# Null-key attention: scores from float32r parts in three passes, two heads on the two row halves of the array

**Profile.** One profiled execution on the slowest core, in us unless ns is written; L12 is line 12 of the kernel. 1 busy time (PEld: TensorE's weight loads), 2 busy tenths in 40 slices (PEclk: granted clock), 3 DMA queues, 4 the chain that ended last, 5 costly groups with the idle time before them and its releaser, 6 DMA issues.

```text
span 1354.4 us, 18006 instructions
## 1 busy us (share of the span) xinstructions
PE 1155.1 (85%) x6098; PEld 807.3 (60%) x6098; DVE 808.1 (60%) x1922; ACT 681.6 (50%) x1623; POOL 525.6 (39%) x670
## 2 busy tenths in 40 slices
PE   4468699999828999887989999968999799999767
PEld 2236477777612444655667777745777567676655
DVE  8744588888768772477667776664111344444454
ACT  2223377666511555365757877752433365655121
POOL 8200467777750000043647666672000243344110
PEclk7577699999965997889889999986999899999979
DMA  4311000000012230120000000314000100000000
GB/s 158 110 48 54 0 1 1 0 1 1 0 52 66 99 98 2 36 90 0 1 1 1 0 1 1 125 52 172 1 0 1 64 0 1 1 1 1 1 1 16
DMA packets 24540, 42.73 MB, mean 32 GB/s; under 512 B 3424, under 2 KB 22144, under 8 KB 23168
## 3 DMA queue, kind: packets, MB, share of 16 engines
q1 hardware_dynamic: 24448, 41.58, 8.7%
HBM read 36.95 MB, written 4.46 MB: 31 GB/s over the span
## 4 chain that ended last, share of the span: by engine, by line
PE 67%; DVE 16%; ACT 8%; POOL 3%; issue 3%; DMA 1%; SPq 1%; DVEq 0%; ACTq 0%; POOLq 0%
PE psum L1410 7%; PE psum L1031 5%; PE psum L1021 5%; PE psum L770 4%; PE psum L1991 4%; PE psum L780 4%; ACT region_d L1476 3%; PE psum L336 3%; PE psum L298 3%; PE psum L309 3%; PE psum L2029 2%; PE psum L1397 2%; PE psum L1979 2%; PE psum L1974 2%; PE psum L2005 2%
## 5 line engine op out<-in xcount | busy, mean ns | idle before, releaser
L1410 PE MATMUL psum<-gated_parts 128*128 128x512 f32 x768 | 198.5, 413 | 16.7 <-DVE region_d L1581 15.8
L1410 PEld LDWEIGHTS psum<-gated_parts 128*128 128x128 f32 x768 | 142.6, 193 | 68.7 <-DVE region_d L1581 33.3
L1650 POOL TENSOR_TENSOR region_d<-region_d 128x256 f32<-128x256 f32 x128 | 102.5, 801 | 119.2 <-DVE region_d L1581 117.8
L132 POOL TENSOR_TENSOR rstd<-var_eps,minus_half 128x4 f32<-128x4 f32 x16 | 16.3, 1024 | 324.1 <-DVE var_eps L92 322.0
L1106 ACT ACTIVATE rounds_work<-psum,region_c 128x512 f32<-128x512 f32 x128 | 87.0, 689 | 60.9 <-PE psum L1021 60.9
L1269 POOL TENSOR_TENSOR parts<-rounds_work,parts 128x512 fp32r<-128x512 f32 x64 | 108.9, 1722 | 0.0
L1172 DVE TENSOR_TENSOR parts<-rounds_work,parts 128x512 fp32r<-128x512 f32 x64 | 84.8, 1362 | 27.4 <-POOL parts L1266 27.4
L2102 DVE TENSOR_REDUCE work_behind<-psum 128x2 f32<-128x514 f32 x64 | 44.4, 694 | 91.3 <-PE psum L1991 90.7
L1031 PE MATMUL psum<-parts,split 128*128 128x512 f32 x384 | 98.1, 405 | 0.0
L1476 ACT ACTIVATE region_d<-psum,gated_work 128x128 f32<-128x128 f32 x256 | 75.1, 439 | 45.0 <-issue 26.2
L1581 DVE SCALAR_TENSOR_TENSOR region_d<-psum,ctx,region_d 128x128 f32<-128x128 f32 x256 | 71.7, 343 | 43.1 <-ACT region_d L1476 39.6
(11 more groups left out here) (374 smaller groups left out, 2411.7 us busy)
## 6 DMA issues: line engine op xcount, KB each, us to landing
region_a<-in_l1v SPq DMA_DIRECT2D x1, 4096.0 KB, 12.9
work_behind<-in_l1o SPq DMA_DIRECT2D x1, 4096.0 KB, 12.1
region_a<-in_l2f SPq DMA_DIRECT2D x1, 4096.0 KB, 13.3
work_behind<-in_l3f_small SPq DMA_DIRECT2D x1, 4096.0 KB, 19.7
region_a<-in_l3f SPq DMA_DIRECT2D x1, 2080.0 KB, 8.1
region_c<-in_l0f SPq DMA_DIRECT2D x1, 2076.0 KB, 12.2
region_c<-in_l3x SPq DMA_DIRECT2D x1, 2048.0 KB, 7.9
front_work<-q_parts SPq DMA_DIRECT2D x24, 64.0 KB
```

The source lines that it names most:

```text
L1410: ins = pe.matmul(bank[2 * (n % 2) + c], src[a][:, t * P:(t + 1) * P], weights[b][:, piece(c)], start=m == 0, stop=m == len(PASSES) - 1)
L1650: pool.tensor_tensor(tile[:, 0:2, :], tile[:, 0:2, :], tile[:, 2:4, :], ALU.add).then_inc(k.pool_chain, 1)
```

**Starting point.**

| | us |
|---|---|
| time, median of 3 | 1356.1 (1355.16 to 1358.35) |
| the profiled execution | 1356.21 |
| its span | 1354.4 |
| its mean granted TensorE clock | 0.902 |
| PE busy in the span | 1155.1 (85%) |
| DVE, ACT, POOL busy in the span | 808.1, 681.6, 525.6 |
| score matmuls, first to last start | 1071.4 to 1254.7 |

**Task.**

```python
q = split_heads(x @ Wq)                     # 16 heads of 64, x after a layer norm
k, v = split(context @ Wkv, 2)
k = concatenate((null_k, k)); v = concatenate((null_v, v))     # 257 keys
sim = einsum('bhid,bhjd->bhij', q * 64 ** -0.5, k)
attn = softmax(sim)
out = einsum('bhij,bhjd->bhid', attn, v)
x = x + layer_norm(out.reshape(b, n, 1024) @ Wout)
```

**Modification.** The q and k of each pair are kept as two float32r parts, a high part (the rounded value, written by ScalarE) and a low part (what is left, written by VectorE in 32 new operations of 512 columns, which read the PSUM bank of the projection after ScalarE). q is no longer kept twice with zeros. A score is the sum of three float32r matmuls (high by high, high by low, low by high) into one PSUM bank. Each uses only the 64 rows of its head; those of the two heads lie on the two halves of the array's rows, write to different banks, and are given in turns. There are 12 of them per step, of 258 columns (the null key stands twice), where there were 4 of 257. The scores of both items of the next step are given together, ahead of this step's two turns, and wait for both exponentials of this step. Projections wait for VectorE's low parts where they take over a bank. Two of the eight output tiles move to the space of the context.

```diff
--- before
+++ after
@@ -1898,17 +1898,19 @@
     PAIRS, DH = 8, 64
     NK = S + 1
     ITEMS = 2 * B
     CHUNKS = ("q", "k", "q", "k", "v", "v")
     MADE_IN = ((0, 1), (2, 3), (4,), (5,))
-    k.carve_from(REGION_B)
-    q = [[k.carve(F32, T) for _ in range(2)] for _ in range(2)]
-    kT = [k.carve(F32, B, NK) for _ in range(2)]
+    parts = k.null_parts
+    q_part = [[parts[:, (2 * i + a) * T:(2 * i + a + 1) * T] for a in range(2)] for i in range(2)]
+    NK2 = NK + 1
+    k_part = [[parts[:, 4 * T + (2 * i + a) * B * NK2:4 * T + (2 * i + a + 1) * B * NK2].rearrange("p (b n) -> p b n", b=B)
+               for a in range(2)] for i in range(2)]
+    PASSES = ((0, 0), (0, 1), (1, 0))
+    scale = float(DH) ** -0.5
+    k.carve_from(0)
     V = [k.carve(F32, NT, P) for _ in range(2)]
     mark = k.carve_mark()
     PR = [k.carve(F32, TPB, NK) for _ in range(4)]
@@ -1922,7 +1924,9 @@
     free_a = k.region["A"][:, L3F_WORDS:]
     in_a = free_a.shape[1] // T
     oT = [free_a[:, p * T:(p + 1) * T] for p in range(in_a)]
-    oT += [k.carve(F32, T) for _ in range(PAIRS - in_a)]
+    free_ctx = k.ctx_sb[:, :, :].rearrange("p t c -> p (t c)")
+    oT += [free_ctx[:, i * T:(i + 1) * T] for i in range(2)]
+    oT += [k.carve(F32, T) for _ in range(PAIRS - in_a - 2)]
     EN = k.carve(F32, NT, 2 * PAIRS)
     NVW = k.carve(F32, D)
     NM, den, rec = (k.carve(F32, 4, TPB) for _ in range(3))
@@ -1937,6 +1941,7 @@
     nvw_sb = sem("nvw_sb")
     proj_psum = sem("proj_psum")
     proj_sb = sem("proj_sb")
+    proj_low = k.count("packed_rest", 4 * PAIRS)
     score_psum = sem("score_psum")
     max_ready = sem("max_ready")
     exp_ready = sem("exp_ready")
@@ -1967,6 +1972,9 @@
             cols, dst = slice(p * P, (p + 1) * P), bank[6 + n % 2]
             if n >= 2:
                 pe.wait_ge(proj_sb, n - 1)
+                before, chunk = divmod(n - 2, len(CHUNKS))
+                if chunk < 4:
+                    pe.wait_ge(*proj_low.at(4 * before + chunk + 1))
             if what == "q":
                 ins = pe.matmul(dst, W("q")[:, cols], k.xnT[:, h * HALF:(h + 1) * HALF], start=True, stop=True)
             elif what == "k":
@@ -1980,17 +1988,24 @@
                                         W("v")[:, c, cols], start=c == 0, stop=c == 1)
             ins.then_inc(proj_psum, 1)
 
-        def scores(g):
-            p, b, j = g // ITEMS, g % ITEMS // 2, g % 2
-            if j == 0 and b % 2 == 0:
+        def scores(p, b):
+
+            g = ITEMS * p + 2 * b
+            if b % 2 == 0:
                 pe.wait_ge(proj_sb, len(CHUNKS) * p + b + 2)
+                pe.wait_ge(*proj_low.at(4 * p + b + 2))
             if g >= 2:
-                pe.wait_ge(exp_ready, g - 1)
+                pe.wait_ge(exp_ready, g)
             for t in range(TPB):
                 tt = b * TPB + t
-                ins = pe.matmul(bank[2 * (g % 2) + t][:, 0:NK], q[p % 2][j][:, tt * P:(tt + 1) * P],
-                                kT[p % 2][:, b, :], start=True, stop=True)
-            ins.then_inc(score_psum, 1)
+                for n, (c, d) in enumerate(PASSES):
+                    for j in range(2):
+                        rows = slice(j * DH, (j + 1) * DH)
+                        ins = pe.matmul(bank[2 * j + t][:, 0:NK2], q_part[p % 2][c][rows, tt * P:(tt + 1) * P],
+                                        k_part[p % 2][d][rows, b, :], start=n == 0, stop=n == len(PASSES) - 1,
+                                        tile_position=(j * DH, 0))
+                        if t == TPB - 1 and n == len(PASSES) - 1:
+                            ins.then_inc(score_psum, 1)
 
         def turn(g):
 
@@ -2008,15 +2023,14 @@
 
         for c in range(len(CHUNKS)):
             project(0, c)
-        pe.wait_ge(null_ready, 1)
-        scores(0)
-        scores(1)
+        pe.wait_ge(null_ready, 4)
+        scores(0, 0)
         for p in range(PAIRS):
             for b in range(B):
                 g = ITEMS * p + 2 * b
+                if g + 2 < ITEMS * PAIRS:
+                    scores(*divmod(B * p + b + 1, B))
                 for i in range(2):
-                    if g + i + 2 < ITEMS * PAIRS:
-                        scores(g + i + 2)
                     turn(g + i)
                 if p + 1 < PAIRS:
                     for c in MADE_IN[b]:
@@ -2063,11 +2077,9 @@
             src = bank[6 + n % 2]
             act.wait_ge(proj_psum, n + 1)
             if what == "q":
-                for j in range(2):
-
-                    ins = act.activation(q[p % 2][j][:, h * HALF:(h + 1) * HALF], src, ACT.Copy, scale=W("half")[:, j:j + 1])
+                ins = act.activation(q_part[p % 2][0][:, h * HALF:(h + 1) * HALF], src, ACT.Copy, scale=scale)
             elif what == "k":
-                ins = act.activation(kT[p % 2][:, 2 * h:2 * h + 2, 0:S], src.rearrange("p (b n) -> p b n", b=2), ACT.Copy)
+                ins = act.activation(k_part[p % 2][0][:, 2 * h:2 * h + 2, 0:S], src.rearrange("p (b n) -> p b n", b=2), ACT.Copy)
             else:
                 ins = act.activation(V[p % 2][:, 4 * h:4 * h + 4, :], src.rearrange("p (t n) -> p t n", t=4), ACT.Copy)
             ins.then_inc(proj_sb, 1)
@@ -2114,6 +2126,22 @@
                 dve.wait_ge(av_psum, g // 2 - 1)
             dve.tensor_copy(PT[g % 4].rearrange("p a n -> p (a n)"), bank[4 + g % 2]).then_inc(pt_sb, 1)
 
+        def low_projections(p, c):
+            n, h = len(CHUNKS) * p + c, c // 2
+            src = bank[6 + n % 2]
+            dve.wait_ge(proj_sb, n + 1)
+            if CHUNKS[c] == "q":
+                cols = slice(h * HALF, (h + 1) * HALF)
+                ins = dve.scalar_tensor_tensor(out=q_part[p % 2][1][:, cols], in0=src, scalar=scale,
+                                               in1=q_part[p % 2][0][:, cols].bitcast(F32), op0=ALU.mult, op1=ALU.subtract)
+            else:
+                high = k_part[p % 2][0][:, 2 * h:2 * h + 2, 0:S]
+                ins = dve.tensor_tensor(k_part[p % 2][1][:, 2 * h:2 * h + 2, 0:S], src.rearrange("p (b n) -> p b n", b=2),
+                                        high.bitcast(F32), ALU.subtract)
+            ins.then_inc(proj_low.semaphore, 1)
+
+        for c in range(4):
+            low_projections(0, c)
         maxima(0)
         maxima(1)
         reciprocals(0)
@@ -2129,6 +2157,10 @@
             copy_turned(g + 1)
             if more:
                 reciprocals(g + 3)
+            p, b = divmod(g // 2, B)
+            if p + 1 < PAIRS and b < 2:
+                for c in MADE_IN[b]:
+                    low_projections(p + 1, c)
         dve.wait_ge(x_biased, 1)
         mean_var, rstd = k.ctx_work["mean_var"], k.ctx_work["rstd"]
         rows = k.pair(6).rearrange("p a (t d) -> p (a t) d", t=4)
@@ -2151,9 +2183,13 @@
     def gpsimd(pool):
         k.norm.gpsimd(pool, use)
         pool.wait_ge(k.weights[name], 32)
+        null = W("nk").unsqueeze(1).broadcast_to([P, B, 2])
         for i in range(2):
-            ins = pool.tensor_copy(kT[i][:, :, S:NK], W("nk").unsqueeze(1).broadcast_to([P, B, 1]))
-        ins.then_inc(null_ready, 1)
+            pool.tensor_copy(k_part[i][0][:, :, S:NK2], null).then_inc(null_ready, 1)
+        pool.wait_ge(null_ready, 2)
+        for i in range(2):
+            pool.tensor_tensor(k_part[i][1][:, :, S:NK2], null, k_part[i][0][:, :, S:NK2].bitcast(F32), ALU.subtract)\
+                .then_inc(null_ready, 1)
         pool.wait_ge(k.norm.ready, NT * (use + 1))
         pool.tensor_tensor(k.x[:, :, :], k.x[:, :, :], W("ln_bias").unsqueeze(1).broadcast_to([P, NT, P]), ALU.add)\
             .then_inc(x_biased, 1)
@@ -2547,6 +2583,7 @@
             stages.append(patch_attention(k, "l2x", 4, k.weight_views("l2x", L2X), ahead))
         if last_stage >= 6:
             stages.append(dense_experts(k, "l2f", 5, 8, k.weight_views("l2f", L2F, "l2f_small", L2F_SMALL), routing=False))
+        k.open_null()
         if last_stage >= 7:
             stages.append(null_key_attention(k, "l3x", 6, k.weight_views("l3x", L3X, "l3x_small", L3X_SMALL)))
         if last_stage >= 8:
@@ -2707,6 +2744,13 @@
         self.work = self.work_extent.enter_context(self.nc.sbuf_tensor("work_behind", [P, WORK], F32))
         self.region["B"] = self.work[:, 0:REGION_B]
 
+    def open_null(self):
+
+        self.work_extent.close()
+        self.region["B"] = self.work_extent.enter_context(self.nc.sbuf_tensor("region_b_last", [P, REGION_B], F32))
+        self.null_parts = self.work_extent.enter_context(self.nc.sbuf_tensor("null_parts", [P, NULL_PARTS], F32R))
+        self.work = self.work_extent.enter_context(self.nc.sbuf_tensor("null_work", [P, WORK - REGION_B - NULL_PARTS], F32))
+
     def release_work(self, kept):
 
         self.work_extent.close()
@@ -2750,6 +2794,7 @@
 REGION_B = 8192
 AHEAD_AT = 12800
 SPLIT = 4096
+NULL_PARTS = 4 * 1024 + 4 * 4 * 258
 GATED_PARTS = 10 * 1024
 PARTS = 5120
 WORK = REGION_B + 18090
@@ -2763,7 +2808,7 @@
```

(6 more changed lines are left out.)

**Effect.** The kernel now needs 1.7% less time.

| | before | after |
|---|---|---|
| time, median of 4 runs, us | 1355.63 (1354.33 to 1358.35) | 1331.49 (1330.98 to 1334.54) |
| the profiled execution, us | 1356.21 | 1331.66 |
| its span, us | 1354.4 | 1329.9 |
| its mean granted TensorE clock | 0.902 | 0.898 |

The ratio is 0.9827, with a 95% interval of 0.9807 to 0.9848: the change made the kernel 24.1 us (1.7%) faster, 20.6 to 26.2 us by the interval.

What follows compares the result with a forecast made beforehand. The prediction took TensorE as the bound: fourteen steps gain 1.0 us, fourteen 0.4, four lose 0.3, about 18 us; minus 2 for the stage's start and small slips, 16 us. It forecast 1340 us, between 1331 and 1353.

Steps and rivals of the forecast that it cites:

- TensorE bounds the steps: Where the change acts, TensorE is busy without a gap at clock 1.00; only the scores move, 1.93 us for four before.
- Price of a float32r matmul of 258 columns: In the scores: 0.11 to 0.13 us each, so twelve given one after another take 1.3 to 1.5 us.
- The overlap of the row halves: In the scores: matmuls run two at a time, twelve in about 0.65 to 0.8 us, 0.9 with a start.
- The step with q and k: A step that also projects q and k chunks falls from 6.4 us to 5.4, fourteen steps gaining 1.0 each.
- VectorE's queue: Maxima and copies before the values, near 2.9 us, hold v steps at 5.2 us; the last pair's four lose 0.3 each.
- The start of the stage: At the stage's beginning, together with small slips, 2 us are taken off the gain of about 18 us.
- The strongest case for slower: Row halves do not overlap: scores save only 0.5 us a step, VectorE takes that back, 1361 us; slower had chance 0.09.

**Why the prediction was right, and which of its terms were off.**

The forecast was 1340 us (1331 to 1353), faster with a chance of 0.83. The kernel took 1331.49 us, faster, at the very edge of the range: the gain was 24 us where 16 had been forecast. That it stayed inside by half a microsecond is partly luck: two things that the forecast did not have, a fall of the clock (2.7 us lost) and an earlier start of the stage (2.8 us won), happened to cancel. A step below is one batch for a pair of heads: 14 steps also project q and k of the next pair, 14 project v, and the last pair's four project nothing. The turns are the transposes of the probabilities.

**The main cause.** The kernel is faster because the score matmuls of the two heads of a pair run at the same time on the two halves of the array's rows. With the same twelve float32r matmuls put on one half (head 1 then reads head 0's rows, so its own scores are left out), the scores of a step took 1.62 us instead of 0.91, a step 0.7 us more, and the kernel 1358.2 us, no faster than before (ratio 1.0009, 0.9991 to 1.0028). The halves alone, with one float32 pass, saved 0.71 us of the 0.87 in a step with projections, four fifths, and gave a ratio of 0.9857 though some 3 us went to a fall of the clock in the stage's first step. Three float32r passes alone, over all rows (the separation of the heads left out), gave 0.995. Both together, the change, are 0.9827.

**TensorE bounds the steps, and the scores are the term that moves: right.** Steps with projections were chains of matmuls alone, before and after. Projections (0.86, 1.72, 1.79 us) and values (1.01 us) kept their durations, the scores went from 1.93 us to 0.91.

**Price of a float32r matmul of 258 columns, 0.11 to 0.13 us, taken from a group of 512 columns at 0.26 us: right.** In one half they start 0.12 us apart. (Twelve are then 1.3 to 1.6 us, not 1.3 to 1.5 as the forecast had it, and 1.62 with the start was measured.) A fourth pass, four matmuls more, cost 0.24 us a step, two prices and not four.

**The overlap of the row halves, inferred from the overlap of the value matmuls on two column halves: right.** The value matmuls of the kernel before, on two column halves, took 1.01 us for four. From them the forecast took 0.9 us for the twelve score matmuls, with a start; 0.91 was measured. The two matmuls of a couple start 3 ns apart, in different PSUM banks. The Trainium skill's page "TensorE: Matmul & The Clock Gate", in the section on packing small matmuls, says that matmuls on distinct row groups run concurrently with starts about 4 ns apart; this trace agrees with 3 ns.

**The step with q and k: 5.4 us forecast, 5.53 measured.** The forecast kept the turns at 0.88 us; they take 1.02 behind matmuls of 64 rows. With the float32r scores over all 128 rows they took 0.87.

**The term that was mis-sized: VectorE's queue.** The forecast said that steps with v would be held at 5.2 us by VectorE's two maxima and two copies, and that the last pair's steps would lose 0.3 us each. Measured: 4.74 us for a v step, which is TensorE's own sum (0.92 + 1.02 + 1.79 + 1.01), and 4.64 in the last pair, a gain of 0.26. The forecast had added up recorded durations of 0.69 us to 2.9 and allowed 1.2 us ahead of the first maximum and 1.0 behind the queue (which is 5.1 us, not the 5.2 that it wrote). The operations start 0.60 us apart, though each is recorded with 0.67 to 0.69: the queue is 2.55 us, and it begins 1.01 us after the scores. So VectorE allows a step of 4.63 us (1.01 + 2.55 + 0.06 to the values' start + 1.01 to the next scores), just under TensorE's 4.74; of the changed kernel's v steps only one was longer than TensorE's sum (4.98 us, with the values waiting for VectorE's copy). The shorter queue was to be seen in the trace before. The maximum there starts at 1250.25 us, and behind it stand, in the same timeline:

```profile
1250.86 0.16 DVE L2109 RECIPROCAL work_behind<-work_behind 128x2 f32<-128x2 f32 x1
1250.93 0.67 DVE L2115 COPY work_behind<-psum 128x512 f32<-128x512 f32 x1
```

From the maximum's start to the copy's end are 1.35 us, where the sum of the three durations is 1.52. Over 14 v steps the error is 0.46 us each, over three steps of the last pair 0.56 each, some 8 us together. The other terms take 3.3 us off again: 0.13 us too much was hoped for in each of 14 q and k steps (1.8), 1.2 us too much was charged to the start, and 2.7 us were lost to the clock, which the forecast did not have. That makes 21 us, where the stage's own gain is about 22; the rest of the 24 lies ahead of the stage.

**The start of the stage: 2 us forecast with small slips, 0.8 measured.** The kernel with float32 scores on the halves, which has no subtractions, started its scores 0.8 us sooner after the stage's first transposes.

**The clock: not in the forecast.** At the end of the stage TensorE waits for VectorE and GpSimd (in one stretch it was busy for 1.38 of 3.00 us), and then the granted clock went from 1.00 to 0.50 for some 7 us, so that the last values took 1.98 us in place of 1.08 and the transposes behind them 1.81 in place of 0.97. The kernel before kept 1.00 there. With the first sixteen output matmuls (2.44 us for 1.79) and the last step, about 2.7 us of the gain went that way.

**The strongest case for slower, 1361 us if the halves did not overlap: near in its time, not in its way.** It had the scores save 0.5 us a step and VectorE's queue take that back. With all matmuls on one half the kernel took 1358.2 us, but the scores saved 0.31 us (1.93 to 1.62), the turns took 0.14 more, and most steps with projections stayed bound by TensorE and were 0.16 us shorter than before. Longer steps of the last pair (5.33 us for 4.90), a start of the scores 0.8 us later and two falls of the granted clock, 1.7 us by the first alone, made up for it. That the number came near is in part luck.

**A part of the difference of 24 us is no effect of the change.** In the two profiled executions the stage began 2.8 us apart, behind identical code, and other kernels with that code began it up to 4.5 us apart. The stage's own gain, by its steps and edges, is about 22 us, inside the interval of 20.6 to 26.2.

**What to carry to other kernels.**

Two matmuls with a contraction of 64 rows cost one when each has its own half of the array's rows (and its own PSUM bank, as in every kernel here; two in one bank were not tried), in float32 as in float32r; zero-padding each to 128 rows (as here before) pays for both. Price such a change as half the number of matmuls times the start-to-start interval in the trace, not the recorded duration. Do the same for the queue of the engine that comes next: the sum of recorded durations overstated VectorE's queue here (2.9 us against 2.55), and with 0.2 us too much ahead of the queue that hid a third of the gain.

**What was not expected of the hardware.**

- The order in which the matmuls of two row halves are given hardly matters within a dozen: head by head (three for one half, then three for the other) they still started in couples, 10 ns apart, and the steps were the same within 0.01 us. The semaphore increments put matmuls of one half ahead of earlier ones of the other, if the chip was given them in the order of kernel.py. The Trainium skill's page "TensorE: Matmul & The Clock Gate", in the section on packing small matmuls, states that matmuls start and end strictly in program order, with no reordering. The records of this run differ: the ninth and the twelfth matmul given are recorded within 10 ns of each other, behind the ten others, in all 32 steps. The measurement decides here, for matmuls on different row groups; with all twelve on one half the increments stood at the last two, as given.
- The fall of the granted clock at the end of the stage (to 0.50, for some 7 us) came in the four kernels that had float32r scores on 64 rows (in turns, head by head, four passes, one half only) and in none of the four others (float32 over 128 rows in both orders, float32 on the halves, float32r over 128 rows), though TensorE waited in all of them. Two stretches of the float32r kernel over 128 rows, whose TensorE was idle for more than half of the first and kept its clock (busy us of PE first, granted clock third from the end):

```profile
1250.00:1254.00 4.00, 1.77 (x15) 0.96 (x14) 2.17 (x6) 2.43 (x9) 2.36 (x4) 1.00 0.01 2
1254.00:1258.00 4.00, 3.06 (x28) 2.16 (x26) 1.29 (x2) 0.56 (x2) 0.00 (x0) 1.00 0.00 0
```

  At the start of the stage, where TensorE waits for the first exponentials, it fell in two of these traces: with float32 on the halves (some 3 us lost) and with all matmuls on one half (1.7 us lost), and not in the six others. One trace of each kernel shows this; why the clock fell in some and not in others was not tried and stays open, and chance is not excluded.
- Going from matmuls on 64 rows to full transposes costs about 0.14 us a step. From the last score's start to the first turn's are 0.21 us, against 0.12 behind scores over 128 rows (in float32, 0.31 against 0.22), and from the first turn's start to the next projection's 0.93 us against 0.87.
- A float32r matmul of 258 columns takes 0.12 us with 64 rows as with 128: rows left idle save nothing by themselves.
